# The last unit's softmax sums of the first attention: added on GpSimd and VectorE, then summed by float16 products

### What is the reference?

```python
scores = jnp.einsum('bhqd,bhkd->bhqk', q, k) * scale + bias
attn = jax.nn.softmax(scores, axis=-1)
a = jnp.einsum('bhqk,bhkd->bhqd', attn, v)
a = a.transpose(0, 2, 1, 3).reshape(B, S, N_HEAD * HEAD_DIM)
return a @ o_w.T
...
x = _layernorm(x + _L0_attn_ref(x, ...), axis=-1)
x = _layernorm(x + _L0_xattn_ref(x, ctx_512, ...), axis=-1)
```

### What was edited?

The last unit's exponentials are added as those of the others are, but GpSimd adds head 0 alone and VectorE adds head 1 (`add_last`): at step (33, 3), at (34, 0), and at (34, 1) behind the norm's factors and its even tiles. ScalarE and VectorE split both sums into float16 halves at (34, 2), and `last_sums` becomes 16 float16 products of one column. In the second attention the square roots of two norms are taken one step earlier, at 171 and 251 instead of 172 and 252.

```diff
                                        "rt0 rt1 rt2 ld_id ld_bias st_pe st_ev st_r st_l st_f wo cst wsa wsb woa wob ones "
                                        "pe_a act_a act_v dve_a moved0 moved1 moved2 pe_b dve_b pe_rows act_rows pe_s dve_s act_s pool_p act_ps "
                                        "pool_lo pe_sum dve_r pe_o act_o dve_o pe_e0 pe_e1 dve_x act_x pool_x "
-                                       "emb ld_emb wsp cst2 w2_in w2_hi w2_lo ld_ctx bias pe_br act_br dve_br dve_e1 ld_id16")
+                                       "emb ld_emb wsp cst2 w2_in w2_hi w2_lo ld_ctx bias pe_br act_br dve_br dve_p dve_e1 dve_lo ld_id16")
         moved = [sm[f"moved{c}"] for c in range(3)]
         W_UNIT, RING = 3 * P, 12
         whi, wlo = sb("whi", [P, KC, PAIRS * W_UNIT], F16), second.early.rearrange("p (k w) -> p k w", k=KC)
         natk = second.natk
         wohi, wolo, wost = sb("wohi", [P, PAIRS, C], F16), sb("wolo", [P, PAIRS, C], F16), second.wost
-        ones, ones32 = sb("ones", [P, 1], F16), sb("ones32", [P, 1])
+        ones = sb("ones", [P, 1], F16)
         carrier = sb("carrier", [1, 4])
         near = sb("near", [P, H1, REACH])
         rtile = sb("rtile", [P, 3, 2, BAND], F16)
...
             def last_sums():
-                u = UNITS - 1
-                pe.wait_ge(sm["act_s"], 8 * UNITS)
+                pe.wait_ge(sm["dve_lo"], 2)
                 pe.wait_ge(sm["act_rows"], 2 * UNITS)
-                pe.wait_ge(sm["ones"], 2)
                 for h in range(2):
                     for qb in range(NT):
-                        for kb in range(NT):
+                        for i in range(2):
                             n = h * NT + qb
-                            mm = pe.matmul(bank_a[:, n:n + 1], pt[:, (8 * u + 2 * kb + h) % RING, qb * P:(qb + 1) * P], ones32[:, :],
-                                           start=kb == 0, stop=kb == NT - 1)
+                            mm = pe.matmul(bank_a[:, n:n + 1], psh[h][:, i, qb * P:(qb + 1) * P], ones[:, :], start=i == 0,
+                                           stop=i == 1)
                 mm.then_inc(sm["pe_sum"], 1)
             def sums(u):
                 pe.wait_ge(sm["pool_lo"], 2 * u + 2)
                 if u == 0:
-                    pe.wait_ge(sm["ones"], 2)
+                    pe.wait_ge(sm["ones"], 1)
                     turned.done(pe)
                 else:
                     pe.wait_ge(sm["dve_x"], 4 * u if u <= LAST else 4 * u - 1)
...
                 act.activation(pt[:, n % RING, ::-1], bank_s[j % 2][:, :], ACT.Exp, scale=SC1 / QS).then_inc(sm["act_s"], 1)
             def high_sum(u, h):
-                act.wait_ge(sm["pool_p"], 6 * u + 5 + h)
+                if u < UNITS - 1:
+                    act.wait_ge(sm["pool_p"], 6 * u + 5 + h)
+                elif h == 0:
+                    act.wait_ge(sm["pool_p"], 6 * u + NT - 1)
+                else:
+                    act.wait_ge(sm["dve_p"], NT - 1)
                 if u > 0:
                     act.wait_ge(sm["pe_sum"], u)
                 act.activation(psh[h][:, 0, :], ps[h][:, :], ACT.Copy).then_inc(sm["act_ps"], 1)
...
                     u = t - 2 if i > 0 else t - 3
                     if i == 2 and 0 <= t - 3 < UNITS:
                         high_o(t - 3)
+                    if (t, i) == (UNITS + 2, 2):
+                        high_sum(t - 3, 0)
+                        high_sum(t - 3, 1)
                     if 0 <= u < UNITS:
                         exponential(u, (i + 3) % 4 * 2)
                     if t < UNITS:
...
             split_w(0)
             split_w(1)
+            def low_sum(h):
+                dve.wait_ge(sm["act_ps"], 2 * UNITS - 1 + h)
+                dve.tensor_tensor(psh[h][:, 1, :], ps[h][:, :], psh[h][:, 0, :], ALU.subtract).then_inc(sm["dve_lo"], 1)
+
+            def add_last(kb):
+
+                u = UNITS - 1
+                dve.wait_ge(sm["act_s"], 8 * u + 2 * kb + 2)
+                if kb == 1:
+                    dve.wait_ge(sm["pool_lo"], 2 * u)
+                else:
+                    dve.wait_ge(sm["dve_p"], kb - 1)
+                dve.tensor_tensor(ps[1][:, :], pt[:, (8 * u + 1) % RING, :] if kb == 1 else ps[1][:, :],
+                                  pt[:, (8 * u + 2 * kb + 1) % RING, :], ALU.add).then_inc(sm["dve_p"], 1)
+
             def low(u, i):
                 n = nat[u % 2]
                 dve.wait_ge(sm["act_a"], 2 * u + 1 + i)
...
                     if (t, i) == (34, 1):
                         norm.factors(dve, 0, B - 1)
                         norm.even(dve, 0)
+                        add_last(3)
                     if i == 2 and 0 <= t - 3 < UNITS:
                         low_o(t - 3)
+                    if (t, i) == (UNITS + 2, 2):
+                        low_sum(0)
+                        low_sum(1)
                     if 0 <= u < UNITS:
                         add_bias(u, (i + 3) % 4 * 2)
                     if t < UNITS and 0 < i < 3:
...
                     if t == 11 and i == 1:
                         dve.wait_ge(sm["cst2"], 3 * DMA)
                         dve.tensor_scalar(second.bias[:, :], second.braw[:, :], WS, None, ALU.mult).then_inc(sm["bias"], 1)
+                    if (t, i) == (33, 3):
+                        add_last(1)
+                    if (t, i) == (34, 0):
+                        add_last(2)
                     for n in statistics_at(t, i):
                         dve.wait_ge(sm["pool_x"], 4 * (n // NT * PAIRS + PAIRS - 1) + n % NT + 1)
                         norm.statistics(dve, n)
...
         def gpsimd(pool):
             pool.memset(ones[:, :], WS).then_inc(sm["ones"], 1)
-            pool.memset(ones32[:, :], WS).then_inc(sm["ones"], 1)
             def add_exponentials(u, kb):
-                for h in range(2):
-                    n = 6 * u + 2 * (kb - 1) + h
+                last = u == UNITS - 1
+                for h in range(1 if last else 2):
+                    n = 6 * u + (1 if last else 2) * (kb - 1) + h
                     pool.wait_ge(sm["act_s"], 8 * u + 2 * kb + h + 1)
                     if kb == 1 and u > 0:
                         pool.wait_ge(sm["pool_lo"], 2 * u - 1 + h)
                     if kb > 1:
-                        pool.wait_ge(sm["pool_p"], n - 1)
+                        pool.wait_ge(sm["pool_p"], n if last else n - 1)
                     pool.tensor_tensor(ps[h][:, :], pt[:, (8 * u + h) % RING, :] if kb == 1 else ps[h][:, :],
                                        pt[:, (8 * u + 2 * kb + h) % RING, :], ALU.add).then_inc(sm["pool_p"], 1)
...
                     u = t - 4 if i > 0 else t - 5
                     if 0 <= u < LAST:
                         add_out(u, (i + 3) % 4)
-                    if i == 3 and 0 <= t - 2 < UNITS - 1:
+                    if i == 3 and 0 <= t - 2 < UNITS:
                         add_exponentials(t - 2, 1)
-                    if i < 2 and 0 <= t - 3 < UNITS - 1:
+                    if i < 2 and 0 <= t - 3 < UNITS:
                         add_exponentials(t - 3, i + 2)
                     if i == 2 and 0 <= t - 3 < UNITS - 1:
                         low_sum(t - 3, 0)
...
         ROWS = ROW_M + 1
         TURN_Y, PRODUCT, ROOT, TURN_X = (
-            [(123, 133), (203, 219), (265, 267)], [(139, 155), (229, 235)], (172, 252), [(187, 197), (259, 261)])
+            [(123, 133), (203, 219), (265, 267)], [(139, 155), (229, 235)], (171, 251), [(187, 197), (259, 261)])
         SCALE = (179, 254)
         LATE_PRODUCT, LATE = (276, 278), 2
         POOLED, FIRST, SECOND, SPREAD, SPLIT0, UP0 = 268, 272, 273, 277, 288, 299
```

### What does the profiler show before the change?

One profiled execution on the slowest core, in us unless ns is written; L12 is line 12 of the kernel. 1 busy time (PEld: TensorE's weight loads), 2 busy tenths in 40 slices (PEclk: granted clock), 3 DMA queues, 4 the chain that ended last, 5 costly groups with the idle time before them and its releaser, 6 DMA issues.

```text
span 1245.8 us, 25220 instructions
## 1 busy us (share of the span) xinstructions
PE 1173.8 (94%) x8917; PEld 538.4 (43%) x8917; DVE 914.2 (73%) x2363; ACT 817.7 (66%) x1575; POOL 523.1 (42%) x528
## 2 busy tenths in 40 slices
PE   6799999999999999998999999899988999999998
PEld 2233434444444444354422333223323366666666
DVE  3577777777777777846888988888886667656564
ACT  4466666666666666644577787777677767666663
POOL 0987778877887788844211211131111140000000
PEclk9899999999999999988999999999999999999999
DMA  6634333433333333203122212112101431423200
GB/s 204 180 95 122 92 97 82 117 82 82 83 83 82 81 84 83 53 1 99 33 73 69 61 53 77 44 44 81 48 27 60 145 135 68 131 90 128 92 18 18
DMA packets 82483, 102.78 MB, mean 83 GB/s; under 512 B 12626, under 2 KB 74066, under 8 KB 82358
## 3 DMA queue, kind: packets, MB, share of 16 engines
q1 hardware_dynamic: 81174, 100.64, 27.9%
q10 hardware_dynamic: 160, 0.39, 0.1%
q0 software_dynamic: 1024, 0.13, 0.1%
HBM read 65.14 MB, written 10.68 MB: 61 GB/s over the span
## 4 chain that ended last, share of the span: by engine, by line
PE 42%; DVE 8%; ACT 2%; issue 2%; ACTq 0%
PE a_s L1391 10%; PE a_m L1377 7%; PE a_o L1310 7%; DVE a_mx L1704 5%; PE a_m L1265 5%; PE a_a L169 3%; PE a_s L1292 3%; PE a_s L1377 2%; ACT a_pt L1524 1%; PE a_s L169 1%; PE a_m L1271 1%; PE a_a L1335 1%; DVE a_r L1716 0%; DVE a_ys L1720 0%; PE a_a L1280 0%
## 5 line engine op out<-in xcount | busy, mean ns | idle before, releaser
L1704 DVE TENSOR_REDUCE a_mx<-a_m 128x1 f32<-128x512 f32 (+3 forms) x512 | 271.9, 584 | 42.8 <-PE a_m L1265 32.3
L1524 ACT ACTIVATE a_pt<-a_s 128x512 f32<-128x512 f32 (+3 forms) x512 | 235.8, 518 | 85.3 <-PE a_s L1292 84.3
L700 ACT ACTIVATE a_pt<-a_s 128x512 f32<-128x512 f32 x256 | 149.5, 597 | 166.7 <-DVE a_s L825 148.5
L816 DVE CUSTOM_DVE_ANT_0 a_junk<-a_m,a_rtile 128x512 f16<-128x512 f32 x256 | 167.3, 687 | 7.6 <-issue 7.6
L913 POOL TENSOR_TENSOR a_ps<-a_ps,a_pt 128x512 f32<-128x512 f32 x124 | 154.8, 1271 | 0.0
L499 PE MATMUL a_o<-a_pt,a_v 128*64 128x512 f32 x512 | 138.1, 617 | 2.6 <-DVE a_a L830 2.5
L1948 POOL TENSOR_SCALAR_AFFINE_SELECT a_pt<-a_pt 128x512 f32<-128x512 f32 x64 | 40.6, 634 | 201.5 <-ACT a_pt L1524 201.5
L825 DVE TENSOR_TENSOR a_s<-a_s,a_near 128x218 f32<-128x218 f32 (+1 forms) x256 | 106.8, 432 | 17.1 <-PE a_s L490 14.7
L805 DVE TENSOR_TENSOR a_nat<-a_a,a_nat 128x512 f16<-128x512 f32 x64 | 44.3, 692 | 90.3 <-ACT a_nat L672 90.3
L489 PE MATMUL a_s<-a_q,a_k 128*128 128x512 f16 x256 | 98.8, 386 | 6.6 <-issue 3.0
L925 POOL TENSOR_TENSOR x_acc<-x_acc,a_part 128x256 f32<-128x256 f32 x120 | 87.1, 726 | 33.7 <-DVE x_acc L848 32.7
(11 more groups left out here) (303 smaller groups left out, 2627.1 us busy)
## 6 DMA issues: line engine op xcount, KB each, us to landing
a_rtile<-lines SPq DMA_DIRECT2D x32, 448.0 KB, 3.9
a_q<-a_nat SPq DMA_DIRECT2D x192, 64.0 KB
a_k<-a_nat SPq DMA_DIRECT2D x192, 64.0 KB
a_vy<-in_Wa SPq DMA_DIRECT2D x12, 1024.0 KB, 4.9
a_vy<-in_Wb SPq DMA_DIRECT2D x12, 1024.0 KB, 8.0
a_qk<-halves SPq DMA_DIRECT2D x40, 128.0 KB, 2.8
halves<-a_held SPq DMA_DIRECT2D x16, 256.0 KB, 2.2
halves<-a_held SPq DMA_DIRECT2D x32, 128.0 KB, 2.4
```

The lines of the kernel that those rows point to most:

```text
L700: act.activation(pt[:, n % RING, ::-1], bank_s[j % 2][:, :], ACT.Exp, scale=SC1 / QS).then_inc(sm["act_s"], 1)
L816: dve.tensor_tensor_reduce(junk[h][:, :], bank_m[h][:, :], rtile[:, u % 3, h, qb * P:qb * P + S], -1 / MAXROW, 3e38, ALU.add, ALU.min, mx[ ...
L1524: act.activation(pt[g % 4][:, h, first:], bank_s[(32 * u + j) % 3][:, first:], ACT.Exp, scale=SC2 / QS).then_inc(sm["act_s"], 1)
L1704: dve.tensor_reduce(mx[u % 2][:, qb, to:to + 1], bank_m[j % 3][:, 0:keys], AX.X, ALU.max).then_inc(sm["dve_b"], 1)
```

### How fast was the old version?

| what | before |
| --- | --- |
| median of 3 runs | 1247.39 us (1246.77 to 1247.82) |
| the profiled execution, its own time | 1247.59 us |
| its span in the trace | 1245.8 us |
| PE / DVE / ACT / POOL busy | 94% / 73% / 66% / 42% |
| mean granted clock of TensorE | 0.982 |
| PE at line 513 (the 64 products) | 548.60 to 559.54 us of the span |
| first instruction of PE behind the barrier | 571.92 us |

### What was expected?

TensorE's 64 float32 products were taken to set the end of the close, with the output and barrier waiting. 1247.4 - 5.9 (earlier reciprocal) - 0.7 (clock), roots zero, gave 1240.8 us, range 1238.0 to 1243.8.

### Faster or slower?

Change in run time: -0.37%.

| what | before | after |
| --- | --- | --- |
| median of the runs compared | 1247.08 us (20 runs, 1240.12 to 1252.44) | 1242.79 us (20 runs, 1237.29 to 1245.77) |
| ratio of after to before | | 0.9963, 95% interval 0.9948 to 0.9978 |
| the profiled execution, its own time | 1247.59 us | 1243.63 us |
| its span in the trace | 1245.8 us | 1241.9 us |
| PE / DVE / ACT / POOL busy | 94% / 73% / 66% / 42% | 94% / 74% / 66% / 43% |

The kernel became faster by 4.3 us of the medians; the interval of the ratio is 2.7 to 6.5 us. Single runs of the kernel before lie up to 12 us apart and of the kernel after up to 8.5 us, so a difference of a microsecond or two can't be read from the times, and the traces have to carry it. The median of the table is that of the runs compared with the kernel after; it differs a little from the 1247.39 us of the first three.

A forecast was written before the change was run, and what follows sets the result against it.

The forecast's parts named there:

- the first term: Close of the first attention: the reciprocal at about 553.7 instead of 559.6 us, 5.9 us less, all on the barrier's path.
- 0.7 us from the clock: TensorE nearly empty from 549 to 554 us: the granted clock falls again for a shorter time, counted as 0.7 us gained.
- nothing at the roots: Second attention: the square roots moved by one step count as zero.
- The last reciprocal 5.9 us sooner: Close of the first attention: VectorE's chain replaces the long float32 products, so it inverts at about 553.7 instead of 559.6.
- the end of the two subtractions: VectorE's chain in the close: the two subtractions end at about 551.2 us, the products at about 551.8.
- GpSimd's additions for head 0: Close: at 1.25 us an add, head 0 is added at about 546.6 us and is not what comes last.
- VectorE's second addition delays the norm's factors by 0.2 us: Close, on VectorE: the second add lies just ahead of the norm's factors and delays them about 0.2 us.
- nothing behind the barrier gives the gain back: After the barrier: nothing there should give back the 5.9 us gained on the path to it.
- The strongest way to no gain: Clock low up to the barrier and beyond (3 us), roots stalling about 1.5 us each (3 us): 1246.8; within 0.2%: 0.09.

### Why was the prediction right in its main term, and off in three of its steps?

The main cause of the gain is the length of the last unit's softmax sums on TensorE. In the kernel before, 64 float32 products of one column ran for 10.94 us while everything that leads to the barrier waited; in the changed kernel 16 float16 products take 0.55 us, and the wait for VectorE's chain takes back a part. Counted from the start of the unit before's sums, the last reciprocal came after 16.65 us and now after 10.66, 5.99 us sooner. Two runs isolate it: with the short products and no additions at all the reciprocal came after 7.93 us and the kernel took 0.9895 of the time before; with all the additions and the long products it came after 17.72 us and the kernel took 1.0018 of the time before. The gain belongs to the products; the additions cost 2.7 us of it. A part of the products' length was itself the low clock, which fell 3 us into them: they followed each other every 107 ns before that and every 205 ns behind it, so that at the full clock all 64 would have taken about 6.9 us by this estimate, and about 4 us of what is gained is low clock that no longer lies over them.

The forecast was 1240.8 us with 1238.0 to 1243.8, and 1242.79 was measured, in its range; the forecast change was 6.6 us, the measured one 4.3 by the medians, 2.7 to 6.5 by the interval of the ratio. By the ratio it was 4.6 us, and in a second comparison 6.2 us (0.9950, 0.9927 to 0.9973; by the medians 4.0). The number came out in its range because the first term carries it; the other two, 0.7 us from the clock and nothing at the roots, were both too favourable, and the range was wide enough for that.

- **The last reciprocal 5.9 us sooner, since VectorE's chain is that much shorter than the long products: right.** It was 5.99 us between the two profiled executions. So close a match is partly luck: with the square roots moved alone in the kernel before, the same part of the program took 16.03 us instead of 16.65, and against that the gain is 5.4 us. In the chain the forecast put the end of the two subtractions at 551.2 us, which is 551.8 with the 0.6 us by which this execution came later to the close, and it was 552.1; from there to the reciprocal it had 2.5 us, and it was 2.1, so that two small errors nearly cancel. GpSimd's additions for head 0 ended 0.7 us later than forecast and did not come last, as forecast.
- **VectorE's second addition delays the norm's factors by 0.2 us: mis-sized.** It delays their start by 0.2 us, but one operation of the factors, on 12 columns, took 0.90 us instead of 0.17, and with it ScalarE's and VectorE's scaling began 0.9 us later, not 0.2. GpSimd was in its third addition for head 0, which ended at 547.92 us, and this operation at 547.94. In the run without additions the same operation took 0.17 us. The subtractions ended only 0.3 us later than forecast for all that, since VectorE worked without a gap behind it.
- **0.7 us back from the clock: wrong.** From the reciprocal to the barrier's end it was 12.30 us before and 12.30 after. The argument was that the clock would fall for a shorter time. It did, for 6.8 us instead of 13.6, but what fell away had lain over the long products and was already counted in their 10.94 us; of the low level behind the reciprocal there were 5.6 us before and 6.1 after (granted clock 0.77 and 0.75). A second trace of the changed kernel had 4.9 us of it and took 11.74 us from the reciprocal to the barrier, and the kernel before with nothing but the roots moved had 4.5 us and took 11.31, so the saving wasn't there in that pair either. With 19 float16 products put into TensorE's idle time the same stretch took 9.62 us at a clock of 0.92. So up to 2.7 us can be had there, but a change that replaces slow products by idle time doesn't earn them, and with those products the whole kernel took 1241.19 us, which isn't clearly less than 1242.8. The Trainium skill, page "TensorE: Matmul & The Clock Gate", section "What's actually happening", says that the gate sets the clock by how busy TensorE has been recently; the trace agrees, with 12.30 and 9.62 us.
- **The moved square roots cost nothing, and nothing behind the barrier gives the gain back: not borne out.** In the profiled executions the stretch behind the barrier grew by 1.5 us (673.9 to 675.4). The moved square roots cost 0.3 us each in every trace: TensorE waits 1.64 us behind one at its new step and 1.30 at the old. With the roots put back alone the changed kernel took 1237.75 and 1238.50 us in two comparisons, 4 to 5 us below the changed kernel; with the roots moved alone, the kernel before took 1246.77 against 1246.83, though its trace was 2.5 us longer behind the barrier. So a cost of the roots beyond 0.6 us is seen only in the times of the changed kernel, it isn't explained by a wait that the traces show, and it is open.

The strongest way to no gain that was named, a low clock up to the barrier and beyond for 3 us and stalls of 1.5 us at each root, had the right ingredients and too large a price: the low clock behind the reciprocal cost about what it had cost before, and the stall at a root grew by 0.3 us, not 1.5.

### What carries over to other kernels?

Where one engine's long tail is replaced by a chain on another, the gain is the tail less the chain, and here both were read from rows of like operations to within half a microsecond. A tail measured at the low clock holds that clock's cost already, so don't count it a second time; and don't count on the clock coming back by itself. Look at what TensorE does in the microseconds that become free: here the clock fell 3 us into products of single columns, and it fell as well where TensorE mostly waited. And put nothing else into such a change: the square roots, moved by one step in the same change, have blurred its measurement, by 3.6 to 5.0 us where the whole change is worth 4 to 6.

### What did the runs show of the hardware?

An addition of two SBUF tensors on VectorE (128 x 512, float32) took 1.04 and 0.85 us while GpSimd was adding too, and 0.69 us when GpSimd had finished; GpSimd's took 1.72 us beside the first of them where two others took 2.49 us together. Even an operation on 12 columns was held up, 0.90 us instead of 0.17, and it ended with GpSimd's addition (547.94 and 547.92 us); in the kernel without the additions it took 0.17. The Trainium skill, page "SBUF — State Buffer", section "SBUF: two separate sides", says that a VectorE operation with two SBUF inputs and a GpSimd operation that reads SBUF exclude each other for the whole instruction. The trace agrees: both sides were held up, VectorE's small operation by 0.7 us, until GpSimd's addition was over, and GpSimd's first addition by about 0.5 us.

64 float32 products of one column took 10.94 us in the kernel before, one in 107 ns at the full clock (2.4 GHz) and one in 205 ns at the low one (1.2 GHz); 16 float16 ones took 0.55 us, 34 ns each, at the full clock. In the close of every kernel but one the granted clock was at its low level for 3.4 to 13.6 us on end ahead of the barrier; in that one, with TensorE kept busy, it fell only 1.5 us ahead of the barrier's end.
